# A long-convolution and masked-MLP layer on eight cores: a new order of work, a forward matrix loaded by summing transfers, and a float32 output projection

## What was changed

Projections 0 to 7 now all stand ahead of the first forward transform, and the others are dealt out between the transforms; all eight inverse groups stand ahead of the last projection. The bank pairs are handed out in the order of use (`PAIR_USES`, `BLOCK_USES`). `in_w` comes in pieces, the first behind four tiles of x. `fwd` is loaded as float32 by eight transfers on GpSimd's queue, one after the other, of which the last four add the low part to what is there (`accum_op`); ScalarE copies the corners that the matrices share. The square roots and reciprocals of both layer norms become a power of -0.5 on GpSimd. The product `v * x1` and four of the eight `combine` steps move from GpSimd to VectorE. The output projection takes one float32 matmul for three float16 ones, so the splits of the gate and of `out_w` go, and the bias is one matmul of two rows. The second norm of the first half is made for four tiles at once. Cut to its core:

```diff
+FWD_CUTS = tuple((rows, mats) for mats in (slice(0, 16), slice(16, NMAT)) for rows in (slice(0, 64), slice(64, P)))
...
-ORDER = (8, 4, 9, 5, 10, 6, 11, 7, 0, 1, 2, 3)
+ORDER = (8, 9, 4, 5, 10, 6, 11, 7, 0, 1, 2, 3)
+BUTTERFLIES = (("k", 0), ("k", 1), ("x", 0), ("x", 1))
+TRANSFORMS = BUTTERFLIES
+Z_OF = {("k", 0): 0, ("k", 1): 1, ("x", 0): 0, ("x", 1): 1}
+PAIR_USES = tuple([("k", 0, p) for p in range(4)] + [("t", 0, 0), ("t", 0, 1)]
+                  + [("k", 1, p) for p in range(2)] + [("t", 1, 0), ("t", 1, 1)] + [("k", 1, p) for p in range(2, 4)]
+                  + [("x", h, p) for h in range(2) for p in range(4)])
+BLOCK_USES = tuple([("p", s) for s in range(11)] + [("i", i) for i in range(2 * NG)] + [("p", 11)])
...
-        prod_even, prod_odd = ([sb(f"{n}_{k}", at + 4 * K * k, [P, 2, 2, W], F32) for k in range(2)]
-                               for n, at in (("prod_even", VX), ("prod_odd", VX + 8 * K)))
+        prods = [[sb(f"prod{i}_{k}", (VX, XS)[i // 2] + 8 * K * (i % 2) + 4 * K * k, [P, 2, 2, W], F32) for k in range(2)]
+                 for i in range(4)]
...
-        out_b = nyq_k[64:65, :]
+        out_b = nyq_k[64:66, :]
...
-            for t in range(NT):
+            def load_x(t):
                 sp.dma_start(x_sb[:, t, :], a["x"][t * P:(t + 1) * P, :]).then_inc(x_in[t], 16)
+            def load_inw(c, first, end):
+                sp.dma_start(inw_f[c][:, :, first * P:end * P],
+                             a["in_w"].rearrange("(k p) n -> p k n", p=P)[:, :, c * D + first * P:c * D + end * P]) \
+                    .then_inc(inw_in[c, first], 16)
+            def load_decay(j):
+                sp.dma_start(decay[:, j:j + 2, :], a["decay"].rearrange("(j p) c -> p j c", p=P)[:, j:j + 2, :]) \
+                    .then_inc(decay_in[j % 4 // 2], 16)
+            for t in range(HALF):
+                load_x(t)
+            load_inw(2, 0, 2)
+            for t in range(HALF, NT):
+                load_x(t)
             sp.dma_start(fw[:, :], a["fw"]).then_inc(fw_in, 16)
-            def load_inw(c):
-                sp.dma_start(inw_f[c][:, :, :], a["in_w"].rearrange("(k p) n -> p k n", p=P)[:, :, c * D:(c + 1) * D]) \
-                    .then_inc(inw_in[c], 16)
-            for c in THIRDS[:2]:
-                load_inw(c)
-            for i, n in enumerate(("fwd_hi", "fwd_lo")):
-                sp.dma_start(fwd_hl[:, i, :, :], a[n]).then_inc(fwd_in, 16)
-            sp.dma_start(decay[:, :, :], a["decay"].rearrange("(j p) c -> p j c", p=P)).then_inc(decay_in, 16)
-            load_inw(THIRDS[2])
+            load_inw(2, 2, 4)
+            load_inw(1, 0, 4)
+            for j in (0, 4, 2, 6):
+                load_decay(j)
             for i, n in enumerate(("inv_hi", "inv_lo")):
-                sp.dma_start(inv_hl[:, i, :, :], a[n]).then_inc(inv_in, 16)
+                sp.dma_start(inv_hl[:, i, 4:NMAT, :], a[n][:, 4:NMAT, :]).then_inc(inv_in, 16)
+                for first in range(2):
+                    sp.dma_start(inv_hl[0:64, i, first:4:2, :], a[n][0:64, 0:4:2, :]).then_inc(inv_in, 16)
+                    sp.dma_start(inv_hl[64:P, i, first:4:2, :], a[n][64:P, 1:4:2, :]).then_inc(inv_in, 16)
+            sp.dma_start(out_b, a["out_b"].partition_broadcast(2)).then_inc(ob_in, 16)
+            sp.wait_ge(k_tap, NT)
+            load_inw(0, 0, 4)
...
-            def merge(b):
-                hl = fwd_hl
-                o = bank((0, 1, 6, 7)[b % 4])
-                wait(pe, mg_ev, b - 3)
-                if b == 0:
-                    for pair, second in enumerate((ident16, minus16)):
-                        to = o.rearrange("p (r k c) -> p k r c", k=2, c=P)[:, pair, :, :]
-                        for rows, at in ((slice(0, 3, 2), ident16), (slice(1, 4, 2), second)):
-                            for i in range(2):
-                                last = mm(to, at[:, :], hl[:, i, rows, :], start=rows.start == 0 and i == 0,
-                                          stop=rows.start == 1 and i == 1)
-                else:
-                    rows = slice(4 * b, min(4 * b + 4, NMAT))
-                    to = o[:, 0:(rows.stop - rows.start) * P]
-                    for i in range(2):
-                        last = mm(to, ident16[:, :], hl[:, i, rows, :].rearrange("p a n -> p (a n)"), start=i == 0, stop=i == 1)
-                last.then_inc(mg_mm, 1)
...
             pe.wait_ge(zt_in, 16)
             filter_layer(0)
             pe.wait_ge(const_in, 16)
             for t in range(HALF):
                 transpose_x(t)
+            pe.wait_ge(inw_l[2], 1)
+            pe.wait_ge(xt_l, HALF)
+            project_half(0, 0)
+            for k in range(2):
+                project_part(1, k, range(1))
+            for t in range(HALF, NT):
+                transpose_x(t)
+            for k in range(2, KD):
+                project_part(1, k, range(1))
             pe.wait_ge(fw_in, 16)
             filter_layer(1)
-            pe.wait_ge(xt_l, HALF)
-            first_part(0)
-            for t in range(HALF, NT):
-                transpose_x(t)
-            first_part(1)
+            pe.wait_ge(xt_l, NT)
+            project_half(0, 1)
+            project_half(1, 1)
             filter_layer(2)
-            pe.wait_ge(xt_l, NT)
-            pe.wait_ge(id_set, 2)
-            pe.wait_ge(fwd_in, 32)
-            for b in range(4):
-                if b == 2:
-                    pe.wait_ge(f_ev, 3)
-                merge(b)
-            for k in range(KD):
-                project_part(0, k, range(1, 2))
-            for b in range(4, NMB):
-                merge(b)
-            for k in range(KD):
-                project_part(1, k, range(1, 2))
+            pe.wait_ge(inw_l[1], 1)
+            project(2)
             pe.wait_ge(f_sin, 3)
-            pe.wait_ge(mg_ev, NMB)
-            for j in range(NT):
+            pe.wait_ge(f_ev, 3)
+            for j in TAPS[:4]:
                 taps(j)
-            project(2)
-            pe.wait_ge(k_tap, NT)
             project(3)
-            for n in range(NPAIR):
-                forward(n)
+            for j in TAPS[4:]:
+                taps(j)
+            for s in range(4, 8):
+                project(s)
+            for p in range(NPAIR):
+                forward("k", 0, p)
             for r in range(2):
                 transpose_vx(0, r)
-            for s in range(4, 8):
+            pe.wait_ge(inw_l[0], 1)
+            for s in (8, 9):
                 project(s)
-            for n in range(NPAIR, 2 * NPAIR):
-                forward(n)
+            for p in range(2):
+                forward("k", 1, p)
             for r in range(2):
                 transpose_vx(1, r)
-            for n in range(2 * NPAIR, 2 * NPAIR + 2):
-                forward(n)
-            pe.wait_ge(inw_l, 3)
-            project(8)
-            for n in range(2 * NPAIR + 2, 3 * NPAIR):
-                forward(n)
-            project(9)
-            for n in range(3 * NPAIR, 4 * NPAIR):
-                forward(n)
+            for p in range(2, NPAIR):
+                forward("k", 1, p)
+            for p in range(NPAIR):
+                forward("x", 0, p)
             project(10)
-            for i in range(4):
+            for p in range(NPAIR):
+                forward("x", 1, p)
+            for i in range(4 * NHALF):
                 inverse(i)
             project(11)
-            for i in range(4, 8):
-                inverse(i)
...
             def out_bias(n):
-                mm(bank(OP_BANK[n]), ones, ob_hi, start=True, stop=False)
-                mm(bank(OP_BANK[n]), ones, ob_lo, start=False, stop=False)
-            def out_high(n, g):
+                mm(bank(OP_BANK[n]), ones, ob_rows, start=True, stop=False)
+            def out_gate(n, g):
                 h, gi = divmod(g, GH)
-                high = g_hi[h][:, gi, n * P:(n + 1) * P]
-                mm(bank(OP_BANK[n]), high, ow_hi[:, g, :], start=False, stop=False)
-                mm(bank(OP_BANK[n]), high, ow_lo[:, g, :], start=False, stop=False)
-            def out_low(n, g):
-                h, gi = divmod(g, GH)
-                last = mm(bank(OP_BANK[n]), g_lo[h][:, gi, n * P:(n + 1) * P], ow_hi[:, g, :],
-                          start=False, stop=g == NG - 1)
+                last = mm(bank(OP_BANK[n]), gates[h][:, gi, n * P:(n + 1) * P], ow[:, g, :], start=False, stop=g == NG - 1)
                 if g == NG - 1:
                     last.then_inc(op_mm, 1)
...
+            pe.wait_ge(ow_in, 16)
+            pe.wait_ge(g_d, 1)
+            for n in range(NT):
+                if n == NTT:
+                    pe.wait_ge(iv_ev, 2 * NG)
+                    pe.wait_ge(up_ev, NJ)
                 out_bias(n)
-            pe.wait_ge(iv_ev, 2 * NG)
-            for n in range(NTT, NT):
-                out_bias(n)
-            pe.wait_ge(ow_h, 1)
-            pe.wait_ge(ow_l, 1)
-            for g in range(GH):
-                pe.wait_ge(g_h, g + 1)
```

(222 more changed lines are left out.)

534 lines of the change are left out of this document (229 added, 305 removed).

## What the kernel has to compute

```python
x = u                                              # (8, 1024, 512)
def attn(u):                                       # u is layernorm(x)
    up = u @ in_w + in_b                           # 512 -> 1536, then channels first
    uc = conv3_causal(up, short_w) + short_b       # depthwise, 3 taps
    x0, x1, v = uc[:, :512], uc[:, 512:1024], uc[:, 1024:]
    h = z                                          # position features
    for w, b in ((w1, b1), (w2, b2), (w3, b3)):
        h = sin(freq * (h @ w + b))
    k = ((h @ mlp_wo) * decay(t)).T                # filter of length 1024
    vx = v * x1
    y = irfft(rfft(vx, n=2048) * rfft(k, n=2048))[..., :1024]
    v = y + vx * filt_bias
    return (v * x0).T @ out_w + out_b
def ffn(x):                                        # x is layernorm(x)
    mask = top4_of_16(softmax(x @ router_w.T + router_b))
    h = relu(where(mask, x @ w1.T + b1, 0))        # 16 blocks of 128
    return where(mask, h, 0) @ w2.T + b2
x = x + attn(layernorm(x))
return x + ffn(layernorm(x))
```

## Where the time went without the edit

| what | before |
|---|---|
| time, median of 3 runs (lowest to highest) | 431.75 us (426.79 to 440.23) |
| profiled execution: span of its slowest core | 425.0 us |
| spans of all cores | 413.7 to 425.0 us |
| mean granted clock, cores 0 and 1 | 0.975 |
| mean granted clock, cores 2 to 7 | 0.915 to 0.923 |
| TensorE busy | 393.5 us (93%) |
| VectorE busy | 330.2 us (78%) |
| ScalarE busy | 166.0 us (39%) |
| GpSimd busy | 89.6 us (21%) |
| chain that ended last, share of TensorE | 76% |
| matmuls of `merge`, busy | 0.8 + 0.4 + 2.6 us |
| matmuls of the output projection, busy, three lines of 32 | 14.2 + 14.0 + 9.5 us |
| one-row bias matmuls, busy, two lines of 8 | 3.5 + 3.6 us |
| product `vx` on GpSimd, 4 of 2720 ns | 10.9 us |

### Its profile

How to read it: one execution, slowest core, us unless ns; L and a number is a source line. 1 busy time by engine, 2 the same in 40 slices (tenths; PEclk the granted TensorE clock), 3 DMA queues, 4 the chain that set the end, 5 groups by cost and what they waited for, 6 DMA issues and landing times.

```text
span 425.0 us, 5915 instructions; the slowest of 8 cores (413.7 to 425.0 us)
## 1 busy us (share of the span) xinstructions
PE 393.5 (93%) x1880; PEld 217.5 (51%) x1880; DVE 330.2 (78%) x498; ACT 166.0 (39%) x203; POOL 89.6 (21%) x49
## 2 busy tenths in 40 slices
PE   1379998799999999999999799999999999999995
PEld 0334456644787658685833365444445444444441
DVE  3784799999804986999999688888878666666667
ACT  2585605324331323172453346666661222222220
POOL 0000002200401954610002860555550000000000
PEclk9999999788888888888878989999999999999999
DMA  7997000000000000220373511333100020000002
GB/s 190 328 285 241 0 0 2 0 0 2 0 0 2 0 2 0 76 74 0 100 202 81 149 51 50 99 101 100 50 0 2 2 99 2 0 1 2 0 2 99
DMA packets 15016, 25.44 MB, mean 60 GB/s; under 512 B 1797, under 2 KB 6021, under 8 KB 14986
## 3 DMA queue, kind: packets, MB, share of 16 engines
q1 hardware_dynamic: 14690, 24.94, 19.4%
q10 hardware_dynamic: 296, 0.12, 0.1%
HBM read 22.96 MB, written 2.10 MB: 59 GB/s over the span
## 4 chain that ended last, share of the span: by engine, by line
PE 76%; DVE 11%; issue 6%; DMA 3%; ACT 2%; SPq 1%; POOL 1%; DVEq 0%; ACTq 0%; POOLq 0%
PE ps L340 19%; PE ps L341 19%; PE ps L342 19%; PE ps L428 12%; DMA inw_f<-in_in_w 3%; DVE xres L1335 1%; PE ps L403 1%; DVE acc_v L979 1%; PE ps L569 1%; SPq L285 1%; DVE ks L987 1%; PE ps L548 1%; PE ps L353 1%; POOL vx L1398 1%; PE ps L549 1%
## 5 line engine op out<-in xcount | busy, mean ns | idle before, releaser
L1335 DVE SCALAR_TENSOR_TENSOR xres<-ps,pick,xres 128x512 f32<-128x512 f32 x128 | 86.8, 742 | 0.0
L428 PE MATMUL ps<-z,fwd 128*128 128x256 f32 x256 | 66.1, 426 | 1.9 <-ACT spec_k L738 1.9
L428 PEld LDWEIGHTS ps<-z,fwd 128*128 128x128 f32 x256 | 55.0, 216 | 12.5 <-issue 3.3
L864 ACT ACTIVATE relu<-ps,b 128x512 f32<-128x512 f32 x32 | 22.0, 687 | 89.2 <-PE ps L342 89.2
L1321 DVE TENSOR_TENSOR hid_lo<-relu,hid_hi 128x512 f16<-128x512 f32 x32 | 24.7, 772 | 41.0 <-ACT hid_hi L867 40.8
L1414 POOL TENSOR_TENSOR w_lo<-wst,w_hi 128x1024 f16<-128x1024 f32 x16 | 36.0, 2257 | 83.0 <-DVE yconv L1188 49.0
L340 PE MATMUL ps<-ht_hi,w_hi 128*128 128x512 f16 (+1 forms) x136 | 49.8, 366 | 0.2 <-DVE ht_lo L1285 0.2
L342 PE MATMUL ps<-ht_hi,w_lo 128*128 128x512 f16 (+1 forms) x136 | 49.8, 366 | 0.0
L341 PE MATMUL ps<-ht_lo,w_hi 128*128 128x512 f16 (+1 forms) x136 | 49.8, 366 | 0.0
L340 PE MATMUL ps<-w_hi,hid_hi 128*128 128x512 f16 x128 | 48.5, 379 | 0.6 <-DVE xres L1335 0.6
L342 PE MATMUL ps<-w_hi,hid_lo 128*128 128x512 f16 x128 | 48.5, 379 | 0.0
(11 more groups left out here) (193 smaller groups left out, 658.6 us busy)
## 6 DMA issues: line engine op xcount, KB each, us to landing
wst<-in_w1t SPq DMA_DIRECT2D x8, 512.0 KB, 4.6
wst<-in_w2t SPq DMA_DIRECT2D x8, 512.0 KB, 4.2
inw_f<-in_in_w SPq DMA_DIRECT2D x3, 1024.0 KB, 13.0
x_sb<-in_x SPq DMA_DIRECT2D x8, 256.0 KB, 7.3
decay<-in_decay SPq DMA_DIRECT2D x1, 2048.0 KB, 24.8
xres<-in_x SPq DMA_DIRECT2D x8, 256.0 KB, 6.3
out<-xres SPq DMA_DIRECT2D x8, 256.0 KB, 2.3
ow<-in_out_w SPq DMA_DIRECT2D x1, 1024.0 KB, 7.1
```

Source lines behind the costliest of these rows:

```text
L428: last = mm(o, fwd[:, at, :], z[tr % 2][:, pos, src, :], start=src == 0, stop=src == 1)
L864: fn(relu[n % 2][:, :], bank(B_HID[n % 3]), ACT.Relu, bias=b1[:, n % NE:n % NE + 1]).then_inc(h_r, 1)
L1335: stt(x1, bank(B_ACC + t), pick[m][:, t * NE + e:t * NE + e + 1], x1, ALU.mult, ALU.add).then_inc(o_d, 1)
```

## A guess before measuring

TensorE, busy 393 of 425 us, was taken to bound the kernel; -5 (start) -3 (merging) -6 (filter transform) +8.7 -2.2 -2 (output projection) = -9.5 us from about 427 us; predicted 418 us, 80% range 409 to 430.

## Timing with the edit

The edit saved 6.9% of the run time.

| what | before | after |
|---|---|---|
| median of 5 runs (lowest to highest) | 427.95 us (426.56 to 440.23) | 417.65 us (397.25 to 418.32) |
| undisturbed runs, after over before | 1 | 0.9309 (95% interval 0.9272 to 0.9346) |
| profiled execution, slowest core | 425.0 us | 396.7 us |
| spans of all cores | 413.7 to 425.0 us | 394.5 to 396.7 us |
| mean granted clock of the cores | 0.915 to 0.975 | 0.994 to 0.998 |

By the ratio of undisturbed runs the kernel is 6.9% faster. In three of the five runs after, two or four cores had a mean clock of 0.92 and took about 416 us while the others took 395 us; these runs make the median, by which the gain is only 2.4%, and are left out of the ratio, whereas before has such cores in nearly every run, also in those that the ratio uses.

A forecast was written before the change was run, and what follows sets the result against it.

The forecast's parts named there:

- The clock as a given: 100 to 120 us: some of the gain is eaten where TensorE, kept busy without a pause, is granted 0.81 of its clock.
- Output projection: Output projection: 32 gates go from 96 slots to 128, plus 8.7 us; bias minus 2.2, splits and handovers about minus 2.
- The four-to-one price: Output projection: a 512-column f32 matmul takes 0.8 us, nearly four f16 ones at full clock, 0.273 us each as measured.
- What the handovers give back: Output projection: removed gate and out_w splits and shorter handovers give back about 2 us.
- The bias term: Output projection: the bias goes from 16 matmul slots to 8, minus 2.2 us.
- The start: Kernel start: the 8.0 us wait for x stays, most of the sine's 6.5 us is filled; 5 us gained.
- Merging matrices by transfers: Forward matrices: summing by transfers frees TensorE of matmuls, 3.8 us busy and partly overlapped, holding about 3 us.
- First transform: Filter transform: four more projections first cover waits for spec_k and vx, 4 us, plus about 2 us of slow starts.
- VectorE as the strongest way to a slower kernel: Transforms: VectorE, given GpSimd's products and half the combines, delays each; kernel 434 us; slower by over 2% given 0.10.
- The predicted loss of 2 to 3 us a transform: Transforms: each waits 2 to 3 us more for VectorE, in the case where the kernel takes 434 us.

## Looking back

### Why the prediction was wrong

The forecast was 418 us (409 to 430), from a sum of -9.5 us; the kernel took 397 to 398 us where no core was slowed. That the median of all five runs was 417.7 us is a coincidence: it mixes a larger gain than forecast with cores that fell to 0.81. The direction was right; three steps were wrong, the clock and the output projection first of all.

**The main cause of the measured 6.9%.** TensorE's longer rests went, and with them the low clock that stood behind them. Without a core at 0.81 the kernel before took 416.4 us (one execution of the fourteen whose cores are on record had that) and the changed one 397.3 to 398.2 us, 18 to 19 us less. On one such core of each kernel that is 10.9 us less rest and 9.4 us less lost in stretches at half clock (1.2 GHz), which stood right behind the rests, against 1.6 us more work. The other 10 us are the level of 0.81: before, in nearly every execution some cores ran at 0.81 of TensorE's clock for about 160 us, which makes 427 us of 416. Behind the first 33 us of the kernel, the change leaves TensorE no rest above 1.4 us, and most of the falls went. That rests bring falls is shown both ways. With a rest of 5.2 us put back at 102 us, the changed kernel took 423 us in five of five executions; in the profiled one, cores that fell took 421 us and cores that did not 401 us. With the two rests of the kernel before (68 to 81 us) filled by needless matmuls, all eight cores stayed at 1.00 up to 170 us in the profiled execution, where in that of before six had fallen at 75 us. A rest is neither enough nor the only way: cores with the same rests stayed up in the same execution, and 12 of 72 cores fell in kernels without a long one.

**The clock as a given: the first step that failed.** The forecast said that "some of it is eaten where TensorE, kept busy without a pause, is granted 0.81 of its clock". It took the low clock for a price of dense work, which the change would pay too. The runs show the reverse: in the profiled execution of the changed kernel TensorE was busy 341 of 350 us from 40 to 390 us on every core, at clock 1.00, and in the five profiled executions that had falls, each came 4 to 9 us behind the end of a rest. The profile before could have told: two of its eight cores ran the same program without the level of 0.81, finished 10 us earlier, and the six others fell 4 to 5 us behind a rest of 1.85 us that all of them took. The Trainium skill (TensorE: Matmul & The Clock Gate, section Seeing it yourself) says that a current limit takes a whole die to 13/16 of the clock once three of its cores run dense matmuls, and holds it there while the load lasts. The level agrees, 0.81; the rest does not: eight dense cores did not bring it, in 23 of 39 executions with falls one pair of a die's cores fell and the other did not, and it ended while the load lasted. The measurement decides.

**Output projection: plus 8.7 us for float32, minus 2.2 for the bias, minus 2 for the splits and shorter handovers.** The second step that failed, and by its last term. The columns cost about what the sum says: at clock 1.00 32 float32 matmuls of 0.9 us are 29.0 us and 96 float16 ones of 0.216 us are 20.7 us, so plus 8.3. The four-to-one price behind it was in part luck: the 0.8 us were read from filter matmuls of 64 rows, not 128, at a pace that VectorE, which takes their results, seems to have set; dealt out in fours they took 0.5 us. What the handovers give back was put at 2 us and was 16. The stage from the last inverse group to the MLP took 53.9 us before, on a core that never fell to 0.81, and 45.8 us after: 8.1 us less, where 4.5 us more was forecast. Before, TensorE rested in it 10.3 us (3.1, 3.5, 2.3 and 1.3 us for VectorE and ScalarE, and less) and lost 7.9 us at 1.2 GHz behind these rests; after, it rested 2.6 us and lost nothing. The core that the forecast read had rested there only 3.5 us, as the low clock filled the gaps. With three float16 matmuls and their splits put back, the stage took 14.1 us longer, some 8 us of that by that experiment's own order: fewer columns, more rests. The bias term was worth nothing: issued twice, the kernel took 397.7 us, as without.

**The start: 5 us. The third step that failed.** The forecast let the first wait of 8.0 us stand and filled the sine's 6.5 us with projection work. The sine's wait did go to 0.2 us, and the first projection starts 4.6 us earlier (26.0 to 21.3 us). But the wait for x grew by 2.7 us, that for its transposed low part by 2.5, and one of 1.0 us for an evacuation is new: ahead of the first transform TensorE rested 18.5 to 19.0 us before and 18.6 us after (17.1 on another core). So hardly any of the 5 us is there. What that stretch did gain, 7.0 us with four more projections in it, is 3.2 us of merges, 2.4 us of the filter matmuls (6.4 to 4.0 us), which the sum did not have, and some smaller parts. That start, merges and first transform together gained 13.2 us where 14 were forecast is luck.

**Merging matrices by transfers: 3 us.** Right in size by the two traces: the merges held 3.2 us. The eight transfers run one after the other from 24 us to about 75 us and are done just as the first transform starts at 75.6 us. The Trainium skill (DMA: Bandwidth & Descriptors, section SWDGE vs HWDGE vs iDMA) ties adding transfers to GpSimd's queue, and that is where the trace has them.

**First transform: 6 us by order.** The 6.2 us are there (22.5 us with its transposes before, 16.3 after). But the reason given, that four projections ahead of it cover the wait, is not enough: with that order alone the kernel took 432.7 us against 428.1, as TensorE then waited 9.8 us for VectorE's second butterfly. The gain needs VectorE to be ahead as well: after, its first convolution starts at 44 us, among the filter matmuls, where before it started at 64 us. That this is what removes the 9.8 us was read from the two traces and not tried by itself.

**VectorE as the strongest way to a slower kernel.** The products and half the combines did load it: it is busy 148 of the 160 us from 40 to 200 us. The middle stage gained nothing against a core of before that never fell to 0.81 (90 us both), and the MLP lost 2.8 us, about 2.4 of it time in which TensorE does nothing; what brings that was not looked into. The predicted loss of 2 to 3 us a transform did not come.

### What to carry to other kernels

Look at each core's clock before adding up a profile: where cores of one execution differ, the one with the highest mean clock shows best what the schedule costs and where engines really wait, and the slowed one hides its waits (3.5 us of rest in the output stage on one core, 10.3 us on the other). Then look at that core's own stretches at half clock behind rests: they belong to the price of the rest. In this kernel a rest of TensorE of some us could cost several times its length (5.2 us cost 6 to 7 us on the cores that did not fall and 25 us on the others), so removing rests was worth more than saving columns. Filling only some of them was not: with two filled, cores fell later, at the MLP, and the median stayed. A change of order is only worth what the engine behind it can deliver in time: check the second engine's order too.

### What the runs showed of the hardware that was not expected

- Cores fell to 0.81 in pairs (0 and 1, 2 and 3, 4 and 5, 6 and 7), in every execution whose cores are on record. Often the other pair of the same die did not fall in that execution; sometimes both pairs of a die did.
- Behind the 5.2 us rest, which ended at 106 to 107 us, TensorE was granted 0.50 of its clock (1.2 GHz), for 3 us on core 3 and 6 us on core 0, then 1.00, and six cores fell to 0.81 together at 114 to 115 us. The low clock lasted about 160 us: 75 to 235 us before, about 115 to 275 us here and with the order alone, 225 to 387 us with two rests filled, 235 to 396 us with the float16 output.
- It is a matter of chance: 12 of 72 cores in the changed kernel and its twin with the bias twice, 8 of 32 with 2.8 us, 32 of 40 with 5.2 us. The last two ran in turn on one chip, so the longer rest brings more falls; between 2.8 us and none the counts do not decide. Length is not all: in the profile of before six of eight cores fell behind 1.85 us. The rests in the first 33 us, up to 10.7 us long, brought no fall in any profile.
- What in a restart brings it, and why 12 of 72 cores fell without a long rest, stays open.
